# DLRM tower on one core: the last group's second gram ahead of layer 2, its own place for that gram, loads from two queues, four gram stores a tile

## The chip, the cores and the metric

The kernel runs on one core of one Trainium2 chip. The metric is the device time of one execution in microseconds; lower is better. Engines are called as in the profile: PE is TensorE, DVE is VectorE, ACT is ScalarE, POOL is GpSimd, SP is SyncE. SPq, ACTq and POOLq mark the DMA-issuing instructions of SP, ACT and POOL, which each of these engines works through in its own order with its other instructions.

## The reference

For each of 2048 samples, 26 embedding rows of 128 values are looked up and put beside one dense vector of 128 values. All pairs of these 27 vectors are multiplied to dot products, and the 351 products and the dense vector go through a tower of three layers:

```python
combined = concatenate([dense[:, None, :], e], axis=1)       # 2048 x 27 x 128
z = einsum('bfd,bgd->bfg', combined, combined)[:, iu, ju]    # the 351 pairs f < g
h = concatenate([z, dense], axis=1)                          # 479 columns
h = maximum(h @ W_top1 + b_top1, 0)                          # 512
h = maximum(h @ W_top2 + b_top2, 0)                          # 256
y = h @ W_top3                                               # 1
```

## The kernel before, in words

**Tiles and groups.** 2048 samples are 16 tiles of 128; two tiles (b = 0 and 1) make a group q, so there are 8 groups and LAST is 7. A group is finished one round late: while group q is looked up and multiplied, the three layers of group q-1 run.

**A group on PE** (`first_tile`, L556, and the loop of L574). Nine small tables are looked up by matmuls with one-hot columns (L410, 18 products a table, made from a rounded and a remainder part). The other 17 tables are gathered by POOL with one indirect DMA for each table and tile (L372), 272 in all, into `emb`; PE transposes them in five batches a tile, four of four tables and one of one (`transpose_batch`, L421), and ACT (first tile) or DVE (second tile) copies each batch from `ps_t` into `featT`. Then come the grams: 4 chunks a tile, 8 matmuls each, four samples packed into one matmul (`gram_chunk`, L446). ACT copies each chunk to `gram` (L815), where feature and packed sample share the partition: row f*4+j.

**From gram to layer 1.** The 351 pairs must become rows of `x1`, that is, partitions. SP stores the upper part of `gram` to `scratch` in DRAM (`store_gram`, L301): for each of the four packed samples j two transfers, one of 12 rows f and one of 14, from the diagonal block's first column on, so eight transfers a tile. Each run of consecutive bytes is 32 samples, 128 B. When both tiles are stored, nine transfers of three rows f each (`BLOCKS`, L64, the last has two) bring the pairs from `scratch` to `x1` (`pack_x1`, L313). `x1` has three row blocks kt of pairs and a fourth, kt = 3, for the dense columns. ACT and DVE split `x1` into a rounded and a remainder part (`split_x1`), and each layer's product is three matmuls (`split_products`, L471): four output blocks m of layer 1 (`layer1`), two of layer 2 (`layer2`), one column of scores a tile (`layer3`). ACT and DVE split the output of layer 1 (`relu1`, `split_h1`), ACT makes the output of layer 2 (`relu2`), and `copy_scores` takes the scores.

**The last group** has no next group to hide its layers in, and is written out by hand (L601 to L633). Its features of the second tile go to `feat_last` with a sample's features side by side, padded to 32, so that its gram (`last_gram_chunk`, L458) has a sample's rows on 26 partitions; ACT and DVE copy two of the four packed samples each to `last_gram` (L817, L657), which lies over the first 26 partitions of `gram`, the buffer that the first tile's stores read; both engines wait for those stores first. Transfers from `last_gram` straight to `x1` need no DRAM: three on SP (kt = 0), three on ACT (kt = 1), three on POOL (kt = 2). The first tile of the last group still goes through DRAM, with `pack_x1(LAST, 1)`: nine transfers on SP. The layers of the last group use plain fp32 matmuls, one tile at a time, with `w1_last` and `w2_last` (`last_layer1`, `last_layer2`, `last_layer3`), loaded over the lookup tables once these are used up (L341).

**Order at the end.** Each engine works through its own list, and semaphores are the only ties. PE's list: `first_tile(LAST)`; layers 1 and 2 of group LAST-1 with two transpose batches among them; layer 3; layer 1 of the last group's first tile; the last transpose batch (i = 4); the second tile's four gram chunks; layer 2 of the first tile; the dense block of layer 1 of the second tile; layer 3 of the first; the rest of the second. SP's list: eight stores, then nine loads of the first tile, then three loads of the second, then the output. In the trace a plain fp32 matmul shows as two MATMUL records.

Of the kernel before, what the change touches and what calls it, by code (L numbers as in the profile page):

```python
# [75 lines left out]
STORES = [(0, 12), (12, PAIR_G - 12)]  # L76
N_STORES = PACK * len(STORES)

# [27 lines left out]
def build(nc, dense_t, ids, ids_t, tables, w1, w2, b2, w3, scratch, out):  # L106
# [10 lines left out]
    with ctx:  # L117
# [27 lines left out]
        last_gram = gram_all[0:PAIR_G, :].rearrange("f (g s) -> f g s", g=PAIR_G)  # L145
        with ExitStack() as ctx2:
            w1_last = under("w1_last", [128, KT1, HIDDEN1])
            w2_last = under("w2_last", [128, M1, HIDDEN2])
            h1_last = under("h1_last", [128, M1, GCOLS])
            feat_last = under("feat_last", [128, TILE, ROWS])  # L150
        table_high = sb("table_high", [OH_PARTS, N_ONEHOT, OH_ROWS * DIM], fp32r)
# [67 lines left out]
        last_x1_packed = [sem(f"last_x1_packed{kt}") for kt in range(PAIR_KT)]  # L219
# [44 lines left out]

        def last_block(f, kt, row):

            n, g = block_size(f)
            return x1[row:row + n * g, kt, tile_cols(1)], last_gram[f:f + n, f:PAIR_G, :]
# [5 lines left out]
        last_h1_banks = [ps[:, 0:TILE] for ps in ps_m + ps_t]  # L274
        last_h2_banks = [ps_g[1][:, m * CHUNK // 2, :] for m in range(M2)]
        last_y = ps_g[0][:, 0, 0:SLOTS]
# [14 lines left out]
        @block.sync  # L291
        def _(sp):
            sp.dma_start(ids_all[:, :, :].rearrange("p t f -> p (t f)"), ids_v).then_inc(ids_loaded, 16)
            for i in range(N_ONEHOT):
                src = tables[ONEHOT_TABLES[i]].rearrange("(p k) d -> p (k d)", k=OH_ROWS)
                for p in (slice(0, LOAD_PARTS), slice(LOAD_PARTS, OH_PARTS)):
                    sp.dma_start(table_raw[p, i, :], src[p, :]).then_inc(table_loaded[i], 16)
            for n, (src, raw, _, _) in enumerate(weights):
                sp.dma_start(raw[:, :, :], src).then_inc(weights_loaded[n], 16)

            def store_gram(q, b):  # L301

                sp.wait_ge(gram_copied, CHUNKS * (SLOTS * q + b + 1))
                if q > 1:

                    sp.wait_ge(x1_packed, 16 * N_MOVES * (q - 1))
                for j in range(PACK):
                    for f, n in STORES:
                        sp.dma_start(scratch[q % 2, f:f + n, f:PAIR_G, b * TILE + j * GMM:b * TILE + (j + 1) * GMM],  # L309
                                     gram[f * PACK + j:(f + n - 1) * PACK + j + 1:PACK, j, f:PAIR_G, :])\  # L310
                            .then_inc(gram_stored[b], 16)

            def pack_x1(q, tiles):  # L313
# [4 lines left out]
                for b in range(tiles):  # L318
                    sp.wait_ge(gram_stored[b], 16 * N_STORES * (q + 1))
                for f, kt, row in BLOCKS:  # L320
                    n, g = block_size(f)
                    cols = slice(0, tiles * TILE)
                    sp.dma_start(x1[row:row + n * g, kt, cols], scratch[q % 2, f:f + n, f:PAIR_G, cols])\  # L323
                        .then_inc(x1_packed, 16)

            def load_dense(q):

                sp.wait_ge(dense_copied, q)
                sp.wait_ge(dense_high, q)
                sp.wait_ge(dense_low, q)  # L330
                sp.dma_start(x1[:, PAIR_KT, :], dense_t[:, q * GCOLS:(q + 1) * GCOLS]).then_inc(dense_loaded, 16)

            for q in range(LAST):
                store_gram(q, 0)
                load_dense(q + 1)
                store_gram(q, 1)
                pack_x1(q, SLOTS)


            sp.wait_ge(onehot_used, HALVES * GROUPS)  # L340
            sp.dma_start(w1_last[:, :, :], weights[0][0]).then_inc(last_weights_loaded, 16)  # L341
            sp.dma_start(w2_last[:, :, :], weights[1][0]).then_inc(last_weights_loaded, 16)
            store_gram(LAST, 0)
            pack_x1(LAST, 1)
            sp.wait_ge(last_gram_copied[0], CHUNKS)
            sp.wait_ge(last_gram_copied[1], CHUNKS)
            for move in KT_BLOCKS[0]:
                sp.dma_start(*last_block(*move)).then_inc(last_x1_packed[0], 16)

            sp.wait_ge(y_copied, GROUPS)  # L350
            sp.dma_start(out_v, y[:, :]).then_inc(out_stored, 16)
            sp.wait_ge(out_stored, 16)

        @block.gpsimd
        def _(pool):
# [22 lines left out]
            pool.wait_ge(x1_low_made, LAST)  # L378
            pool.wait_ge(last_gram_copied[0], CHUNKS)
            pool.wait_ge(last_gram_copied[1], CHUNKS)  # L380
            for move in KT_BLOCKS[2]:
                pool.dma_start(*last_block(*move)).then_inc(last_x1_packed[2], 16)  # L382

        @block.tensor
        def _(pe):
# [126 lines left out]
            def layer3(u):  # L512
# [3 lines left out]
                for b in range(SLOTS):  # L516
                    for kt in range(M2):
                        last = nc.tensor.matmul(ps_y[:, b:b + 1], h2[:, kt, tile_cols(b)], w3_sb[:, kt:kt + 1],  # L518
                                                start=(kt == 0), stop=(kt == M2 - 1))
                last.then_inc(y_made, 1)  # L520

            def last_layer1(b, kts):

                for kt in kts:
                    if kt < PAIR_KT and b == 1:
                        pe.wait_ge(last_x1_packed[kt], 16 * len(KT_BLOCKS[kt]))
# [7 lines left out]
            def last_layer2(b):  # L534
                for kt in range(M1):
                    if b == 0:
                        pe.wait_ge(last_h1_odd, kt + 1)
                    elif kt % 2 == 0:
                        pe.wait_ge(last_h1_even, kt // 2 + 1)
                    else:  # L540
                        pe.wait_ge(last_h1_odd, M1 + kt // 2 + 1)
# [6 lines left out]
            def last_layer3(b):  # L548
                pe.wait_ge(last_h2_even, b + 1)
                pe.wait_ge(last_h2_odd, b + 1)  # L550
                for kt in range(M2):
                    last = nc.tensor.matmul(last_y[:, b:b + 1], h2[:, kt, tile_cols(b)], w3_sb[:, kt:kt + 1],
# [3 lines left out]
            def first_tile(q):  # L556

                products_and_transposes(q)
                if q > 1:
                    layer3(q - 2)  # L560
# [75 lines left out]
        def _(dve):  # L636
# [20 lines left out]
            def copy_last_gram(c):  # L657
                dve.wait_ge(gram_made, SLOTS * CHUNKS * LAST + CHUNKS + c + 1)
                if c == 0:

                    dve.wait_ge(gram_stored[0], 16 * N_STORES * GROUPS)
# [78 lines left out]
            def last_relu1(b, m):  # L740
                dve.wait_ge(last_h1_made, b * M1 + m + 1)
                nc.vector.tensor_scalar(h1_last[:, m, tile_cols(b)], last_h1_banks[m], 0.0, None, op0=ALU.max)\
                    .then_inc(last_h1_odd, 1)
# [8 lines left out]
            dve.wait_ge(vectors_loaded, 32)  # L752
            for b in range(SLOTS):
                if b == 1:
                    for m in range(1, M1, 2):
                        last_relu1(b, m)
# [5 lines left out]
        def _(act):  # L762
# [46 lines left out]
            def copy_gram(q, b, c):  # L809
                act.wait_ge(gram_made, CHUNKS * (SLOTS * q + b) + c + 1)  # L810
                if c == 0 and (q, b) != (0, 0):

                    act.wait_ge(gram_stored[1 - b], 16 * N_STORES * (q + b))
# [3 lines left out]
            def copy_last_gram(c):  # L817
                act.wait_ge(gram_made, SLOTS * CHUNKS * LAST + CHUNKS + c + 1)
                if c == 0:
                    act.wait_ge(gram_stored[0], 16 * N_STORES * GROUPS)  # L820
# [12 lines left out]
            def relu1(u):  # L833
                for m in range(M1):
# [50 lines left out]
            relu1(LAST - 1)  # L885
            relu2(LAST - 1)
            copy_scores(LAST - 1)
# [11 lines left out]
            for move in KT_BLOCKS[1]:  # L899
                act.dma_start(*last_block(*move)).then_inc(last_x1_packed[1], 16)  # L900
            for b in range(SLOTS):
                for m in range(0, M1, 2) if b == 1 else []:
# [6 lines left out]
            act.wait_ge(y_made, GROUPS)  # L909
            nc.scalar.activation(y[:, SLOTS * LAST:], last_y, ACT.Copy).then_inc(y_copied, 1)  # L910
# [49 lines left out]
```

## Time and profile before

| | us |
|---|---|
| median of 3 runs | 394.92 |
| lowest and highest of the 3 | 390.42, 395.36 |
| the profiled execution | 393.65 |
| its span, first to last instruction | 391.8 |
| PE busy / POOL / DVE / ACT in the span | 360.8 / 261.4 / 226.2 / 155.3 |
| mean granted clock of PE, as a share of full | 0.974 |

The profiled execution is 1.85 us longer than its span. A window row shows busy time by engine, the number of instructions in parentheses, then the granted PE clock (1.00 is 2.4 GHz, 0.50 is 1.2 GHz), the mean busy share of the DMA engines and their GB/s. A timeline row shows start, duration, engine, line, operation, what is written and read, and in brackets the idle time before it with what ended it; consecutive instructions of a kind are merged (x4). The chain is the work that ended last, followed back from the last instruction.

### The profile page before, as it was taken

The page shows a single profiled execution, that of the slowest core. Times are in us where ns is not written, and L with a number is a line of the kernel's source. Part 1 is how long each engine was busy: PE and PEld are TensorE (multiplying, and loading weights), DVE is VectorE, ACT ScalarE, POOL GpSimd, SP SyncE. Part 2 cuts the span into 40 slices and gives each one's busy share as a digit, 9 for nine tenths or more (in the row PEclk, how much of TensorE's full clock was granted, in tenths as well). Part 3 has the DMA queues.
Part 4 walks back from the last instruction along what each step waited for, and adds up shares of the span by engine and source line. Part 5 has one row for each costly group of instructions (what it writes and reads, how often), then busy time and mean ns, then how long its engine had stood idle before and what let it go on. Part 6 is the DMA issues. An engine that isn't in the chain of part 4 may idle for free.

```text
span 391.8 us, 7670 instructions
## 1 busy us (share of the span) xinstructions
PE 360.8 (92%) x3184; PEld 354.8 (91%) x3184; DVE 226.2 (58%) x199; ACT 155.3 (40%) x266; POOL 261.4 (67%) x282
## 2 busy tenths in 40 slices
PE   1987889998999999999999999999999999993967
PEld 0876789998999999999999999999999999993857
DVE  5997289623991469434981489245953399241310
ACT  3876663342433442343334243344334333423111
POOL 5777777777777777777777777777777777710010
PEclk9999969999999999999999999999999999996997
DMA  8994243314232323223331423233332323620010
GB/s 203 246 280 127 59 90 82 95 47 95 66 95 70 68 75 89 86 62 84 71 102 55 90 60 84 86 71 78 78 92 58 92 68 93 219 53 20 2 20 1
DMA packets 50126, 34.39 MB, mean 88 GB/s; under 512 B 38009, under 2 KB 43574, under 8 KB 50093
## 3 DMA queue, kind: packets, MB, share of 16 engines
q1 hardware_dynamic: 40262, 15.68, 17.2%
q0 software_dynamic: 8864, 17.91, 16.3%
q8 instruction: 25, 0.41, 0.4%
q10 hardware_dynamic: 967, 0.33, 0.4%
q14 instruction: 8, 0.07, 0.1%
HBM read 29.79 MB, written 3.91 MB: 86 GB/s over the span
## 4 chain that ended last, share of the span: by engine, by line
PE 70%; POOL 16%; issue 6%; DMA 4%; SPq 3%; DVE 1%; ACT 0%
PE ps_g L410 26%; PE ps_g L453 18%; POOL emb L372 16%; PE ps_t L428 6%; PE ps_m L472 4%; PE ps_m L474 4%; PE ps_m L473 4%; PE ps_g L467 2%; PE ps_m L389 2%; SPq L309 2%; PE ps_m L529 1%; SPq L323 1%; DMA x<-gram 1%; PE ps_m L518 1%; PE ps_t L529 1%
## 5 line engine op out<-in xcount | busy, mean ns | idle before, releaser
L372 POOL DMA_INDIRECT emb<-in_tbl_dram,ids_all x272 | 258.7, 951 | 84.8 <-issue 80.8
L644 DVE TENSOR_TENSOR onehot<-ps_m,row_id 128x2048 fp32r<-128x2048 f32 x72 | 159.9, 2281 | 22.1 <-PE ps_m L389 22.1
L410 PE MATMUL ps_g<-onehot,table_high 125*128 125x256 f32 x576 | 142.9, 289 | 6.4 <-DVE table_low L703 3.2
L410 PE MATMUL ps_g<-onehot,table_low 125*128 125x256 f32 x576 | 138.6, 281 | 0.0
L410 PEld LDWEIGHTS ps_g<-onehot,table_high 125*128 125x128 f32 x576 | 110.3, 191 | 8.0 <-issue 6.7
L410 PEld LDWEIGHTS ps_g<-onehot,table_low 125*128 125x128 f32 x576 | 110.4, 192 | 0.0
L453 PE MATMUL ps_g<-featT 128*104 128x104 f32 x960 | 94.8, 258 | 1.9 <-DVE featT L655 1.6
L453 PEld LDWEIGHTS ps_g<-featT 128*104 128x104 f32 x960 | 93.1, 175 | 2.5 <-DVE featT L655 1.8
L815 ACT ACTIVATE gram<-ps_g 104x832 f32<-104x832 f32 x60 | 51.8, 863 | 47.6 <-PE ps_g L453 46.2
L786 ACT ACTIVATE featT<-ps_g 128x512 f32<-128x512 f32 (+1 forms) x40 | 22.1, 554 | 68.6 <-PE ps_g L410 62.5
L655 DVE COPY featT<-ps_t 128x512 f32<-128x512 f32 (+1 forms) x35 | 21.2, 605 | 45.3 <-PE ps_t L428 45.3
L428 PE MATMUL ps_t<-ident,emb 128*128 128x128 f32 x272 | 43.0, 274 | 3.3 <-DVE featT L655 1.9
L428 PEld LDWEIGHTS ps_t<-ident,emb 128*128 128x128 f32 x272 | 31.9, 142 | 4.1 <-DMA emb<-in_tbl_dram,ids_all 1.9
L472 PE MATMUL ps_m<-x_high,w_high 127*128 127x256 f32 (+1 forms) x112 | 33.6, 300 | 0.0
L473 PE MATMUL ps_m<-x_low,w_high 127*128 127x256 f32 (+1 forms) x112 | 31.4, 281 | 0.0
L474 PE MATMUL ps_m<-x_high,w_low 127*128 127x256 f32 (+1 forms) x112 | 31.3, 280 | 0.0
L794 ACT ACTIVATE featT<-ps_t 128x512 f32<-128x512 f32 (+1 forms) x40 | 21.2, 532 | 25.0 <-PE ps_t L428 25.0
L389 PE MATMUL ps_m<-ids_cast,ident_r 128*128 128x256 f32 x72 | 21.7, 321 | 6.7 <-DVE ids_cast L696 4.0
L678 DVE SCALAR_TENSOR_TENSOR h_low<-ps_m,h_high 128x256 fp32r<-128x256 f32 x28 | 11.9, 424 | 25.7 <-ACT h_high L836 24.8
L836 ACT ACTIVATE h_high<-ps_m 128x256 fp32r<-128x256 f32 x28 | 10.7, 383 | 36.1 <-PE ps_m L474 35.0
L669 DVE TENSOR_TENSOR x_low<-x,x_high 128x768 fp32r<-128x768 f32 x7 | 6.7, 958 | 27.0 <-ACT x_high L828 27.0
L382 POOL DMA_DIRECT2D x<-gram x3 | 1.9, 647 | 30.3 <-DVE gram L663 30.3
(58 smaller groups left out, 309.0 us busy)
## 6 DMA issues: line engine op xcount, KB each, us to landing
emb<-in_tbl_dram,ids_all POOLq DMA_INDIRECT x272, 2.5
table_raw<-in_tbl_dram SPq DMA_DIRECT2D x9, 448.0 KB
gram_dram<-gram SPq DMA_DIRECT2D x60, 39.0 KB
gram_dram<-gram SPq DMA_DIRECT2D x60, 24.5 KB
w_raw<-in_W_top_dram SPq DMA_DIRECT2D x1, 1024.0 KB, 20.6
w_last<-in_W_top_dram SPq DMA_DIRECT2D x1, 1024.0 KB, 5.5
x<-in_dense_t_dram SPq DMA_DIRECT2D x7, 128.0 KB, 2.4
x<-gram_dram SPq DMA_DIRECT2D x7, 78.0 KB
```

What stands on the lines that cost most here:

```text
L372: pool.indirect_dma_start(out=emb[:, slot, k, :], out_offset=None, in_=tables[GATHERED_TABLES[f]][:, :], in_offset=bass.IndirectOffsetOnAx ...
L389: nc.tensor.matmul(ps_m[i % 2][:, 0:GCOLS], ident_r[:, row:row + 1].to_broadcast([128, 128]), ids_cast[:, :], start=True, stop=True).then_ ...
L410: last = nc.tensor.matmul(onehot_rows(q, i, 1), part[:, i, r * DIM:(r + 1) * DIM], onehot[0:OH_PARTS, half % ONEHOT_BUFS, k, :], start=(r ...
L428: last = nc.tensor.transpose(ps_t[n % 2][:, k * TILE:(k + 1) * TILE], emb[:, slot, k, :], ident[:, :])
L453: last = nc.tensor.matmul(ps_g[n % 2][0:GRAM_M, k, 0:GRAM_M], featT[:, m, 0:PAIR_G, :].rearrange("d f j -> d (f j)"), featT[:, m, 1:FEATUR ...
L472: nc.tensor.matmul(out, w_high, x_high, start=first, stop=False)
L473: nc.tensor.matmul(out, w_high, x_low, start=False, stop=False)
L474: return nc.tensor.matmul(out, w_low, x_high, start=False, stop=final)
L644: nc.vector.tensor_tensor(onehot[:, half % ONEHOT_BUFS, :, :], ps_m[i % 2][:, 0:GCOLS].unsqueeze(1).to_broadcast(shape), rows.unsqueeze(2) ...
L655: nc.vector.tensor_copy(*transposed_batch(q, 1, i)).then_inc(bank_copied[n % 2], 1)
L786: nc.scalar.activation(features(SPLIT + 2 * j, n), onehot_rows(q, 2 * j, n).rearrange("d (f m j) -> d f m j", f=n, j=PACK), ACT.Copy).then ...
L815: nc.scalar.activation(dst, src, ACT.Copy).then_inc(gram_copied, 1)
```

## The change

`STORES` goes: a tile's gram is stored in four transfers, one for each packed sample, with all 26 x 26 entries instead of the upper part in two pieces. `last_gram` gets memory of its own over the used-up tables, and with it both waits for the stores ahead of its copies go. In PE's list all five transpose batches of the second tile run between the blocks of layer 1 of group LAST-1, and its gram chunks stand ahead of layer 2 of that group. Layer 3 of that group moves behind layer 1 of the last group's first tile and writes to the bank of the last scores; its scores and the last group's are copied together at the end. DVE makes both blocks of the output of layer 2 of group LAST-1 (ACT did). ACT's copies of the dense and table features (L892) move between `relu1` blocks 1 and 2. The loads of the last group's first tile are on SP for kt = 0 and 1 (six) and on POOL for kt = 2 (three), and PE waits for each kt by itself rather than for all nine. The ReLU of the first tile is shared by ACT and DVE (DVE did all four); `last_h1_banks` takes the two `ps_t` banks first.

```diff
-STORES = [(0, 12), (12, PAIR_G - 12)]
-N_STORES = PACK * len(STORES)
...
-        last_gram = gram_all[0:PAIR_G, :].rearrange("f (g s) -> f g s", g=PAIR_G)
...
+            last_gram = under("last_gram", [PAIR_G, PAIR_G, TILE])
...
+        def stored_block(q, b, j):
+            return scratch[q % 2, :, :, b * TILE + j * GMM:b * TILE + (j + 1) * GMM], gram[j:GRAM_M:PACK, j, :, :]
+        def packed_block(q, cols, f, kt, row):
+            n, g = block_size(f)
+            return x1[row:row + n * g, kt, cols], scratch[q % 2, f:f + n, f:PAIR_G, cols]
...
-        last_h1_banks = [ps[:, 0:TILE] for ps in ps_m + ps_t]
+        last_h1_banks = [ps[:, 0:TILE] for ps in ps_t + ps_m]
-        last_y = ps_g[0][:, 0, 0:SLOTS]
+        last_y = ps_g[0][:, 0, 0:2 * SLOTS]
...
                 for j in range(PACK):
-                    for f, n in STORES:
-                        sp.dma_start(scratch[q % 2, f:f + n, f:PAIR_G, b * TILE + j * GMM:b * TILE + (j + 1) * GMM],
-                                     gram[f * PACK + j:(f + n - 1) * PACK + j + 1:PACK, j, f:PAIR_G, :])\
-                            .then_inc(gram_stored[b], 16)
+                    sp.dma_start(*stored_block(q, b, j)).then_inc(gram_stored[b], 16)
...
             store_gram(LAST, 0)
-            pack_x1(LAST, 1)
+            sp.wait_ge(x1_high_made, LAST)
+            sp.wait_ge(x1_low_made, LAST)
+            sp.wait_ge(gram_stored[0], 16 * PACK * GROUPS)
+            for kt in range(PAIR_KT - 1):
+                for move in KT_BLOCKS[kt]:
+                    sp.dma_start(*packed_block(LAST, tile_cols(0), *move)).then_inc(last_x1_packed[0][kt], 16)
...
             pool.wait_ge(x1_low_made, LAST)
+            pool.wait_ge(gram_stored[0], 16 * PACK * GROUPS)
+            for move in KT_BLOCKS[PAIR_KT - 1]:
+                pool.dma_start(*packed_block(LAST, tile_cols(0), *move)).then_inc(last_x1_packed[0][PAIR_KT - 1], 16)
+
             pool.wait_ge(last_gram_copied[0], CHUNKS)
...
             def last_layer1(b, kts):
                 for kt in kts:
-                    if kt < PAIR_KT and b == 1:
-                        pe.wait_ge(last_x1_packed[kt], 16 * len(KT_BLOCKS[kt]))
+                    if kt < PAIR_KT:
+                        pe.wait_ge(last_x1_packed[b][kt], 16 * len(KT_BLOCKS[kt]))
...
             for m in range(M1):
                 layer1(LAST - 1, m)
-                if m == 1:
-                    transpose_batch(LAST, 1, 2)
-            layer2(LAST - 1)
-            transpose_batch(LAST, 1, 3)
-            layer3(LAST - 1)
-            pe.wait_ge(last_weights_loaded, 32)
-            pe.wait_ge(dense_loaded, 16 * GROUPS)
-            pe.wait_ge(x1_packed, 16 * N_MOVES * GROUPS)
-            pe.wait_ge(y_copied, LAST)
-            for bank in range(2):
-                pe.wait_ge(bank_copied[bank], bank_uses(bank, N_TILES * T_BATCHES - 1))
-            last_layer1(0, [PAIR_KT] + list(range(PAIR_KT)))
-            pe.wait_ge(last_h1_odd, M1)
-            transpose_batch(LAST, 1, 4)
+                if 2 + m < T_BATCHES:
+                    transpose_batch(LAST, 1, 2 + m)
             features_ready(LAST, 1)
             for c in range(CHUNKS):
                 last_gram_chunk(c)
+            layer2(LAST - 1)
+            pe.wait_ge(last_weights_loaded, 32)
+            pe.wait_ge(dense_loaded, 16 * GROUPS)
+            pe.wait_ge(h2_copied, M2 * LAST)
+            last_layer1(0, [PAIR_KT] + list(range(PAIR_KT)))
             pe.wait_ge(last_gram_copied[0], CHUNKS)
             pe.wait_ge(last_gram_copied[1], CHUNKS)
+            layer3(LAST - 1, last_y)
             last_layer2(0)
             last_layer1(1, [PAIR_KT])
             last_layer3(0)
...
             for m in range(M1):                      # DVE's list
                 split_h1(LAST - 1, m)
-                if m == 1:
-                    copy_transposes(LAST, 2)
-            copy_transposes(LAST, 3)
-            for m in range(M1):
-                last_relu1(0, m)
-            copy_transposes(LAST, 4)
+                if 2 + m < T_BATCHES:
+                    copy_transposes(LAST, 2 + m)
             for c in range(CHUNKS):
                 copy_last_gram(c)
             dve.wait_ge(vectors_loaded, 32)
+            for m in range(M2):
+                dve.wait_ge(h2_made, M2 * (LAST - 1) + m + 1)
+                nc.vector.tensor_scalar(h2[:, m, :], h_bank(m), b2_sb[:, m:m + 1], 0.0, op0=ALU.add, op1=ALU.max)\
+                    .then_inc(h2_copied, 1)
...
-            relu1(LAST - 1)                          # ACT's list
-            relu2(LAST - 1)
-            copy_scores(LAST - 1)
+            relu1(LAST - 1, range(2))
             act.wait_ge(onehot_used, HALVES * GROUPS)
...
+            relu1(LAST - 1, range(2, M1))
             for c in range(CHUNKS):
                 copy_last_gram(c)
```

## Rows read from the trace of the kernel before

**Rows 1.** Windows (columns above); one steady stretch and three of the end.
```profile
208.00:250.00 42.00, 42.00 (x390) 41.89 (x390) 25.67 (x20) 16.21 (x28) 31.80 (x34) 1.00 0.31 78
...
354.40:360.30 5.90, 0.06 (x2) 0.04 (x1) 0.00 (x0) 2.45 (x3) 0.00 (x0) 0.67 0.09 26
360.30:363.20 2.90, 2.90 (x13) 2.90 (x14) 0.00 (x0) 0.00 (x0) 0.00 (x0) 0.50 0.00 0
...
381.00:386.50 5.50, 5.50 (x26) 5.50 (x27) 0.29 (x1) 0.55 (x2) 0.00 (x0) 0.50 0.00 0
```

**Rows 2.** The chain of waits from 330 us on: start, length, what.
```profile
343.38 0.87 ACT gram L815
...
350.51 2.04 DMA gram_dram<-gram
...
358.22 1.88 DMA x<-gram_dram
...
366.74 7.06 PE ps_g L467 x64
...
376.19 4.74 DMA x<-gram
...
388.67 0.36 DVE h L758
```

**Rows 3.** PE's timeline from 343 us on.
```profile
343.53 0.36 PE L472 MATMUL ps_m<-x_high,w_high 127*128 127x256 f32 x1
...
349.70 0.28 PE L472 MATMUL ps_m<-h_high,w_high 128*128 128x256 f32 x1
...
352.67 0.60 PE L428 MATMUL ps_t<-ident,emb 128*128 128x128 f32 x4
353.40 1.05 PE L518 MATMUL ps_m<-w_sb,h 128*128 128x1 f32 x8
...
363.56 0.61 PE L529 MATMUL ps_m<-x,w_last 126*128 126x128 f32 x4
364.01 0.61 PE L529 MATMUL ps_t<-x,w_last 126*128 126x128 f32 x4
...
374.67 2.02 PE L543 MATMUL ps_g<-h_last,w_last 128*128 128x128 f32 x16 [0.90 <-ACT gram L822]
```

**Rows 4.** POOL's timeline: the last two gathers, batches 3 and 4 of tile 15.
```profile
342.63 1.22 POOL L372 DMA_INDIRECT emb<-in_tbl_dram,ids_all  x1 [0.30 <-issue]
344.15 0.94 POOL L372 DMA_INDIRECT emb<-in_tbl_dram,ids_all  x1 [0.30 <-PE ps_t L428]
```

**Rows 5.** The chain of waits from 84 to 125 us: a gather that PE waited for.
```profile
86.60 3.86 DMA emb<-in_tbl_dram,ids_all
```

**Rows 6.** ACT's timeline from 341 us on.
```profile
341.20 0.83 ACT L828 ACTIVATE x_high<-x 128x768 fp32r<-128x768 f32 x1
...
352.51 0.84 ACT L841 ACTIVATE h<-ps_m,b_sb 128x256 f32<-128x256 f32 x2 [2.23 <-PE ps_m L474]
...
354.58 2.36 ACT L892 ACTIVATE feat_last<-featT 128x128 f32<-128x128 f32 x2
...
374.68 3.74 ACTq L900 DMA_DIRECT2D x<-gram  x3
```

**Rows 7.** DVE's timeline from 350 us on.
```profile
350.32 0.42 DVE L678 SCALAR_TENSOR_TENSOR h_low<-ps_m,h_high 128x256 fp32r<-128x256 f32 x1 [1.00 <-ACT h_high L836]
...
366.26 0.37 DVE L655 COPY feat_last<-ps_t 128x128 f32<-128x128 f32 x1 [0.42 <-PE ps_t L428]
```

**Rows 8.** SP's timeline from 326 us on: stores, then loads.
```profile
326.60 6.21 SPq L323 DMA_DIRECT2D x<-gram_dram  x9
...
344.27 7.04 SPq L309 DMA_DIRECT2D gram_dram<-gram  x8
352.63 6.22 SPq L323 DMA_DIRECT2D x<-gram_dram  x9
```

**Rows 9.** DMA queues from 344 to 353 us: packets, MB, share of 16 engines.
```profile
q1 hardware_dynamic: 2136, 0.26, 19.1%
```

More of the change, by code:

```diff
@@ L218, in build @@
         last_weights_loaded = sem("last_weights_loaded")
-        last_x1_packed = [sem(f"last_x1_packed{kt}") for kt in range(PAIR_KT)]
+        last_x1_packed = [[sem(f"last_x1_packed{b}_{kt}") for kt in range(PAIR_KT)] for b in range(SLOTS)]
         last_h1_made = sem("last_h1_made")
@@ L307, in store_gram, with pack_x1 @@
                 for j in range(PACK):
-                    for f, n in STORES:
-                        sp.dma_start(scratch[q % 2, f:f + n, f:PAIR_G, b * TILE + j * GMM:b * TILE + (j + 1) * GMM],
-                                     gram[f * PACK + j:(f + n - 1) * PACK + j + 1:PACK, j, f:PAIR_G, :])\
-                            .then_inc(gram_stored[b], 16)
-            def pack_x1(q, tiles):
+                    sp.dma_start(*stored_block(q, b, j)).then_inc(gram_stored[b], 16)
+            def pack_x1(q):
                 if q > 0:
@@ L317, in pack_x1 @@
                     sp.wait_ge(x1_low_made, q)
[L318 to L324, printed above, removed]
+                for b in range(SLOTS):
+                    sp.wait_ge(gram_stored[b], 16 * PACK * (q + 1))
+                for move in BLOCKS:
+                    sp.dma_start(*packed_block(q, slice(0, GCOLS), *move)).then_inc(x1_packed, 16)
             def load_dense(q):
@@ L336, in _ @@
                 store_gram(q, 1)
-                pack_x1(q, SLOTS)
+                pack_x1(q)
             sp.wait_ge(onehot_used, HALVES * GROUPS)
@@ L347, in _ @@
             for move in KT_BLOCKS[0]:
-                sp.dma_start(*last_block(*move)).then_inc(last_x1_packed[0], 16)
-            sp.wait_ge(y_copied, GROUPS)
+                sp.dma_start(*last_block(*move)).then_inc(last_x1_packed[1][0], 16)
+            sp.wait_ge(y_copied, LAST)
             sp.dma_start(out_v, y[:, :]).then_inc(out_stored, 16)
@@ L381, in _ @@
             for move in KT_BLOCKS[2]:
-                pool.dma_start(*last_block(*move)).then_inc(last_x1_packed[2], 16)
+                pool.dma_start(*last_block(*move)).then_inc(last_x1_packed[1][2], 16)
         @block.tensor
@@ L510, in layer2, with layer3 @@
                     products(m, [M1 - 1]).then_inc(h2_made, 1)
-            def layer3(u):
+            def layer3(u, scores):
                 pe.wait_ge(h2_copied, M2 * (u + 1))
@@ L517, in layer3 @@
                     for kt in range(M2):
-                        last = nc.tensor.matmul(ps_y[:, b:b + 1], h2[:, kt, tile_cols(b)], w3_sb[:, kt:kt + 1],
+                        last = nc.tensor.matmul(scores[:, b:b + 1], h2[:, kt, tile_cols(b)], w3_sb[:, kt:kt + 1],
                                                 start=(kt == 0), stop=(kt == M2 - 1))
-                last.then_inc(y_made, 1)
+                return last
             def last_layer1(b, kts):
                 for kt in kts:
-                    if kt < PAIR_KT and b == 1:
-                        pe.wait_ge(last_x1_packed[kt], 16 * len(KT_BLOCKS[kt]))
+                    if kt < PAIR_KT:
+                        pe.wait_ge(last_x1_packed[b][kt], 16 * len(KT_BLOCKS[kt]))
                     n = KT_ROWS[kt]
@@ L535, in last_layer2 @@
                 for kt in range(M1):
[L536 to L541, printed above, removed]
+                    pe.wait_ge(last_h1_even if kt % 2 == 0 else last_h1_odd, M1 // 2 * b + kt // 2 + 1)
                     for m in range(M2):
@@ L551, in last_layer3 @@
                 for kt in range(M2):
-                    last = nc.tensor.matmul(last_y[:, b:b + 1], h2[:, kt, tile_cols(b)], w3_sb[:, kt:kt + 1],
+                    last = nc.tensor.matmul(last_y[:, SLOTS + b:SLOTS + b + 1], h2[:, kt, tile_cols(b)], w3_sb[:, kt:kt + 1],
                                             start=(kt == 0), stop=(kt == M2 - 1))
@@ L559, in first_tile @@
                 if q > 1:
-                    layer3(q - 2)
+                    layer3(q - 2, ps_y).then_inc(y_made, 1)
                 transpose_batch(q, 1, 0)
@@ L658, in copy_last_gram @@
                 dve.wait_ge(gram_made, SLOTS * CHUNKS * LAST + CHUNKS + c + 1)
-                if c == 0:
-                    dve.wait_ge(gram_stored[0], 16 * N_STORES * GROUPS)
                 for s in range(PACK // 2, PACK):
@@ L736, in _ @@
                 split_h1(LAST - 1, m)
-                if m == 1:
-                    copy_transposes(LAST, 2)
[L740 to L743, printed above, removed]
-            copy_transposes(LAST, 3)
-            for m in range(M1):
-                last_relu1(0, m)
-            copy_transposes(LAST, 4)
+                if 2 + m < T_BATCHES:
+                    copy_transposes(LAST, 2 + m)
             for c in range(CHUNKS):
@@ L752, in _ @@
             dve.wait_ge(vectors_loaded, 32)
+            for m in range(M2):
+                dve.wait_ge(h2_made, M2 * (LAST - 1) + m + 1)
+                nc.vector.tensor_scalar(h2[:, m, :], h_bank(m), b2_sb[:, m:m + 1], 0.0, op0=ALU.add, op1=ALU.max)\
+                    .then_inc(h2_copied, 1)
             for b in range(SLOTS):
-                if b == 1:
-                    for m in range(1, M1, 2):
-                        last_relu1(b, m)
+                for m in range(1, M1, 2):
+                    dve.wait_ge(last_h1_made, b * M1 + m + 1)
+                    nc.vector.tensor_scalar(h1_last[:, m, tile_cols(b)], last_h1_banks[m], 0.0, None, op0=ALU.max)\
+                        .then_inc(last_h1_odd, 1)
                 dve.wait_ge(last_h2_made, b * M2 + 2)
@@ L811, in copy_gram @@
                 if c == 0 and (q, b) != (0, 0):
-                    act.wait_ge(gram_stored[1 - b], 16 * N_STORES * (q + b))
+                    act.wait_ge(gram_stored[1 - b], 16 * PACK * (q + b))
                 dst, src = gram_copy(b, c)
@@ L818, in copy_last_gram @@
                 act.wait_ge(gram_made, SLOTS * CHUNKS * LAST + CHUNKS + c + 1)
-                if c == 0:
-                    act.wait_ge(gram_stored[0], 16 * N_STORES * GROUPS)
                 for s in range(PACK // 2):
@@ L831, in split_dense, with relu1 @@
                 nc.scalar.activation(x1_high[:, PAIR_KT, :], x1[:, PAIR_KT, :], ACT.Copy).then_inc(dense_high, 1)
-            def relu1(u):
-                for m in range(M1):
+            def relu1(u, blocks=range(M1)):
+                for m in blocks:
                     act.wait_ge(h1_made, M1 * u + m + 1)
@@ L899, in _ @@
             for move in KT_BLOCKS[1]:
-                act.dma_start(*last_block(*move)).then_inc(last_x1_packed[1], 16)
+                act.dma_start(*last_block(*move)).then_inc(last_x1_packed[1][1], 16)
             for b in range(SLOTS):
-                for m in range(0, M1, 2) if b == 1 else []:
+                for m in range(0, M1, 2):
                     act.wait_ge(last_h1_made, b * M1 + m + 1)
@@ L908, in _ @@
                     .then_inc(last_h2_even, 1)
-            act.wait_ge(y_made, GROUPS)
-            nc.scalar.activation(y[:, SLOTS * LAST:], last_y, ACT.Copy).then_inc(y_copied, 1)
+            act.wait_ge(y_made, LAST)
+            nc.scalar.activation(y[:, SLOTS * (LAST - 1):], last_y, ACT.Copy).then_inc(y_copied, 1)
 def w1_rows(a, b1, np):
```

## The prediction

> **What bounds the kernel now.** I read the windows first, to see which engine fills which stretch; then the chain of waits over the last 60 us; then each engine's timeline there. In the steady stretch PE is busy for all of its 42 us, at the full clock [rows 1]: nothing that the change does to SP's stores can shorten it. The end is different. Between 354.4 and 360.3 us PE works 0.06 of 5.90 us, and after that idle stretch its granted clock is 0.50, that is 1.2 GHz, for 2.90 us; it is 0.50 again from 381.0 to 386.5 [rows 1]. The chain says what PE lacks [rows 2]: from the last copy of the first tile's gram (343.38) it goes through eight stores, their landing (2.04), nine loads and their landing (1.88) to layer 1 of that tile at 360.3. Only then comes the second tile's gram (7.06), and behind it, with nothing left to cover it, the transfers to `x1` (the last landing 4.74). So the end is two waits for transfers in a row, each with too little PE work beside it. The change moves 10 us of PE work (gram 7.06, layer 2 of group LAST-1) to where they cover both.
>
> **PE's list after, step by step.** Layer 1 of group LAST-1 starts at 343.53 as before; its four blocks with one transpose batch last to 349.70, 6.17 [rows 3]. Two more batches stand in it now, at most 0.60 each by the row of one [rows 3], so PE could begin the gram by 350.9 at the latest. Two things could make it wait longer.
>
> The gathers: batch 3's last starts at 342.63 for 1.22, batch 4's at 344.15 for 0.94 [rows 4]. The slowest landing that PE waited for took 3.86 [rows 5]: 347.7 and 349.0 with it. Transpose 3 would come at about 346.9 and 4 at 348.8; the bounds are 0 and 0.8, and since 3.86 was the exception I take 0.
>
> The feature copies: they now stand on ACT between the ReLUs of blocks 1 and 2. Block 1 is done at about 346.8 (half of 6.17 after the start, with its batch); ReLU 0.42 (half of the pair of 0.84, the same shape), the two copies 2.36, ReLU of block 2 0.42 [rows 6] give 350.1 with signalling; behind it DVE splits block 2 (0.42) and only then copies batch 4 (0.37) [rows 7]: 350.9. So the gram starts at about **351.1**; the bound above is another microsecond, if DVE's earlier copies queue there too.
>
> Gram 7.06 [rows 2] to 358.2. Layer 2, 349.70 to 352.67, is 2.97 [rows 3]: 361.2. Next is a new wait: layer 1 of the last group uses the `ps_m` banks, so PE waits until DVE has made both blocks of `h2`. No row has this form on DVE; ACT's pair took 0.84 [rows 6]. Half of it, the second block alone, is the lower bound, twice it the upper; I take 0.84: 362.0. DVE is free by then, since its gram copies end 0.90 after PE's last gram matmul, by the wait of layer 2 behind them [rows 3].
>
> The rest of the end, all at the clock of 2.4 GHz: four plain matmuls of layer 1 take 0.45 there (363.56 to 364.01) [rows 3]. First tile, eight such: 3.6, 365.6. Layer 3 of group LAST-1, 1.05: 366.7; it covers the first tile's ReLUs. Layer 2, 2.02 [rows 3]: 368.7. Dense block of the second tile 0.9: 369.6. Layer 3 of the first tile, half of 1.05: 370.1. Three pair blocks, 2.7: 372.8. Layer 2 and its wait for the last ReLU, 2.02 + 0.2: 375.0. From that matmul's end to the span's end it is 391.8 - 388.67 = 3.1 as before [rows 2]: **378.2**, which is 13.6 less. The same from the other side: 5.84 of idle time, half of 2.90 and 5.50 at the lower clock (4.2), about 2.8 until the landing at 380.93 and 0.90 ahead of layer 2 come to 13.7.
>
> **What has to be hidden, and what hides it.** Stores: 7.04 for eight is 0.88 each [rows 8]; four end at 347.8, landed at 349.8 with the 2.04. SP's six loads at 6.22 / 9 = 0.69 end at 354.0 [rows 8] and land at 355.9, or 358.7 with the worst landing of 4.74. PE wants kt = 0 at 362.9, after the dense block: 4 to 7 us of cover by gram and layer 2. POOL's three, even at ACT's 1.25 each (3.74 for three [rows 6]) and 4.74, land by 358.3; POOL has nothing else queued but the second tile's three. Second tile: copied at 359.1; SP's three land by 365.9, ACT's, issued until 362.8, by 367.6; PE wants them at 370.1 to 371.9. ACT's issuing holds its ReLUs until 362.8, but these are due at 365. The weights wait and the shared ReLU cost nothing here; if layer 3 did not cover that ReLU it would be 0.4.
>
> The larger stores also run in the seven groups before. A tile has 26 x 26 x 4 = 2704 runs of 128 B in place of 4 x (12 x 26 + 14 x 14) = 2032, 1.33 times as many. In the stretch with one tile's stores 2136 packets took 19.1% of the engines [rows 9], about 13 ns of one engine each: the engines idle between SP's issues, so fewer, larger stores should be over sooner. A denser burst can however delay gathers, and at 86.6 us PE did wait 3.86 for one while stores ran [rows 5]. Once PE has shifted it does not pay again; bounds are a gain of 1 and a loss of 1.3 (a third of 3.86); I take a loss of 0.5.
>
> The Trainium skill, DMA: Bandwidth & Descriptors, Specifications, speaks against this edit: below 512 B per piece a DMA engine reads, modifies and writes, so more short pieces should lengthen the stores. By it the store would grow from 8.3 (344.27 to 352.55) to 11.0; no row here shows the size effect by itself.
>
> The sum is 13.6 - 0.5 = 13.1. The profiled execution took 393.65, which is 1.27 below the median; 393.65 - 13.1 = **380.5**.
>
> **The rivals.** *Late first-tile loads.* If the stores' time goes with the packets, 8.3 x 1.33 = 11.0, they land at 355.3, the six loads are issued by 359.4 and land by 364.2 with 4.74. PE then waits 1.3 at 362.9, and if the clock falls after it as it did at 360.3, 1.45 more: 383.3. Against it stand the idle engines [rows 9]. The Trainium skill, DMA: Bandwidth & Descriptors, section Why a DMA increments its semaphore by 16 and not by 1, has the number of engines divide the outer dimension; by that a load of three rows would run on three engines and land late like this. No row here shows engines singly.
>
> *The clock falls at the new waits* (0.2 at 350.9, 0.84 at 361.2) and stays at 1.2 GHz to the end: the 12.8 us of matmuls from 362.0 on take twice as long, 393.3, no change. For it: 0.50 after 5.84 of idle time. Against it: layer 2 at 374.67 ran at full speed after a wait of 0.90 [rows 3].
>
> *The stores become the bound of every group, and the kernel slower.* The path is store, load, split of `x1`, layer 1. In group LAST-1 the loads are issued by 332.8 and land about 334.7; ACT splits at 341.20 [rows 6, 8], so 6.5 us are spare. Only past that would PE wait, in seven groups. To be 8 us slower it must lose 13.1 + 8 = 21, 3.0 a group: the store of a tile would have to take 8.3 + 9.5 = 17.8, more than twice as long for 1.33 times the packets. Then 402.
>
> *More comes back*: the shorter stores ease the gathers in the first 110 us and DVE's copies come earlier: 377.
>
> **How the numbers follow.** Forecast 0.72 (378.5 to 383), late loads 0.13, clock 0.06, slower 0.03, more 0.06. The range, 376.5 to 386, holds the forecast, late loads and most of the last case, and allows for the spread of the runs shown (390.42 to 395.36). About 2% (8 us) is what a measurement of this kernel can tell from no change. Faster by over 2% are the forecast, late loads and the last case, 0.91, less 0.03 for spread; same: the clock and that spread; slower: the stores.
>
> **What would show it.** Right: the gram's first matmul near 351 and layer 2 behind it without an idle stretch of PE over 1.1 us from 343 to 376; granted clock 1.00 in all of it; SP with four stores a tile; layer 1 of both last tiles released by PE's own order or DVE, not by a transfer. Wrong: a wait of layer 1 for a transfer from `gram_dram` near 363 or from `last_gram` near 370, windows of 0.50 after 362, steady groups longer than before, or a first layer 1 of group LAST-1 later than 344.5.

## The result, and the profile after

The changed kernel takes **378.81 us** (378.29 to 379.31 over four runs), the kernel before 394.14 beside it: a ratio of 0.9626, 95% interval 0.9557 to 0.9695. Measured once more, beside the runs of experiments 6 to 8, it was 378.16, ratio 0.9654 (0.9626 to 0.9681). The forecast was 380.5. The profiled execution took 379.23 with a span of 377.2, 14.6 less than before.

The windows of the changed kernel (columns as in [rows 1]): the steady stretch, layer 1 of group LAST-1, gram and layer 2, the wait for `h2`, layer 1 of the last group, its rest.

```profile
208.00:250.00 42.00, 42.00 (x391) 41.89 (x390) 25.66 (x20) 16.24 (x28) 31.64 (x35) 1.00 0.35 82
...
343.70:350.60 6.90, 6.89 (x60) 6.68 (x57) 4.20 (x6) 4.14 (x6) 1.25 (x2) 1.00 0.42 72
350.60:361.00 10.40, 9.80 (x88) 9.63 (x88) 4.13 (x12) 3.06 (x9) 3.22 (x6) 1.00 0.08 21
361.00:362.30 1.30, 0.57 (x5) 0.60 (x6) 0.58 (x2) 0.00 (x0) 0.44 (x1) 1.00 0.41 52
362.30:368.00 5.70, 5.70 (x53) 5.70 (x53) 0.58 (x2) 0.56 (x2) 0.00 (x0) 1.00 0.08 20
368.00:372.20 4.20, 4.20 (x40) 4.20 (x40) 0.64 (x2) 0.79 (x3) 0.00 (x0) 1.00 0.00 0
```

In the kernel before, PE stood idle for 5.84 us ahead of layer 1 of the last group, as its timeline says in brackets:

```profile
360.29 1.20 PE L529 MATMUL ps_m<-x,w_last 128*128 128x128 f32 x4 [5.84 <-DMA x<-gram_dram]
```

That wait is gone, and so are the two stretches of [rows 1] at a granted clock of 0.50: each of these windows is at 1.00. The steady stretch is what it was. PE's waits from 340 us to the end (who waited, for whom, us, times, longest) are all of them short, and none is for a transfer:

```profile
PE ps_t L541 <- DVE h L741: 0.8, 1, 0.8
PE ps_g L479 <- issue: 0.5, 1, 0.5
PE ps_g L559 <- DVE h L749: 0.5, 1, 0.5
```

The profile puts the second of them, ahead of the gram, down to no engine ("issue"). DVE's timeline names what ended just before: its copy of transpose batch 4, over at 351.03, which the gram at 351.13 reads.

```profile
350.67 0.36 DVE L654 COPY feat_last<-ps_t 128x128 f32<-128x128 f32 x1
```

The chain that ended last, which before ran through SP's stores and loads [rows 2], now stays on PE from the first tile's gram to the scores, but for two short pieces of DVE and that wait:

```profile
350.59 0.55 issue
351.13 7.04 PE ps_g L479 x64
...
360.71 0.89 DVE h L741 x2
...
365.54 0.79 PE ps_g L530 x8
366.32 1.89 PE ps_g L550 x16
...
374.06 0.36 DVE h L749
```

SP's timeline shows what lies beside it, to be held against [rows 8]: four stores, six loads of the first tile, three of the second.

```profile
344.42 3.87 SPq L314 DMA_DIRECT2D gram_dram<-gram  x4
350.52 4.06 SPq L351 DMA_DIRECT2D x<-gram_dram  x6
359.05 2.85 SPq L356 DMA_DIRECT2D x<-last_gram  x3
```

### The profile page after: what moved, and what is told of

Same layout as the page of the kernel before. It is cut to its first block, busy times and chain, and to the rows that moved or that the text cites. A ratio compares the mean times of both kernels' runs of the same rounds, so it can differ in the third digit from the quotient of the medians.

```text
span 377.2 us, 7605 instructions
## 1 busy us (share of the span) xinstructions
PE 355.5 (94%) x3184; PEld 350.3 (93%) x3184; DVE 226.6 (60%) x199; ACT 155.2 (41%) x265; POOL 263.3 (70%) x285
## 3 DMA queue, kind: packets, MB, share of 16 engines
q0 software_dynamic: 9024, 17.98, 18.3%
## 4 chain that ended last, share of the span: by engine, by line
PE 75%; POOL 17%; issue 6%; DMA 2%; DVE 0%; ACT 0%; DVEq 0%
PE ps_g L422 27%; PE ps_g L465 19%; POOL emb L380 17%; PE ps_t L440 6%; PE ps_m L484 5%; PE ps_m L486 5%; PE ps_m L485 5%; PE ps_g L479 2%; PE ps_m L401 2%; PE ps_m L530 1%; DMA emb<-in_tbl_dram,ids_all 1%; PE ps_t L541 1%; PE ps_g L550 1%; PE ps_m L541 1%; DMA ids_all<-in_ids_dram 1%
## 5 line engine op out<-in xcount | busy, mean ns | idle before, releaser
L825 ACT ACTIVATE h_high<-ps_m 128x256 fp32r<-128x256 f32 x28 | 10.8, 386 | 34.8 <-PE ps_m L486 34.8
L485 PEld LDWEIGHTS ps_m<-x_low,w_high 127*128 127x128 f32 (+1 forms) x112 | 21.4, 191 | 0.0
```

Source lines behind the costliest of these rows:

```text
L485: nc.tensor.matmul(out, w_high, x_low, start=False, stop=False)
```

## The experiments

Theory: the order of PE's list carries the gain, since it puts gram and layer 2 beside both transfers. Rival: the transfers carry it, with fewer stores, a second queue and a place of their own.

**1. The order alone.** The changed kernel with all of the old transfers (code is cut at the dots):

```diff
-                    sp.dma_start(*stored_block(q, b, j)).then_inc(gram_stored[b], 16)
+                    for f, n in STORES: ...                      # eight a tile
...
-            last_gram = under("last_gram", [PAIR_G, PAIR_G, TILE])
+        last_gram = gram_all[0:PAIR_G, :].rearrange("f (g s) -> f g s", g=PAIR_G)
...
+                    act.wait_ge(gram_stored[0], 16 * N_STORES * GROUPS)   # DVE too
...
+            for move in BLOCKS: ...                              # nine loads on SP
...
+            pe.wait_ge(x1_packed, 16 * N_MOVES * GROUPS)
```

Expected: 

> The changed kernel with the transfers of the kernel before: eight stores a tile, the second tile's gram copied over the gram buffer (with its waits), the first tile's nine loads all on SP, one wait for all nine. Theory (PE's order carries the gain): eight stores land at 352.6, nine loads are issued by 358.8 and land between 360.7 and 363.6; PE wants them at 361.7, so 0 to 2 us are lost against the changed kernel's 378.8: 378.8 to 381. Rival (fewer stores, two queues and the free place carry the gain): most of the 15 us is lost, 390 or more.

Measured 378.26 beside 392.53, ratio 0.9636 (0.9611 to 0.9661): as much as the whole change. SP's eight stores and nine loads are back:

```profile
343.46 7.01 SPq L318 DMA_DIRECT2D gram_dram<-gram  x8
351.79 6.22 SPq L356 DMA_DIRECT2D x<-gram_dram  x9
358.11 2.73 SPq L361 DMA_DIRECT2D x<-gram  x3
```

Yet PE's waits from 340 us on are the same three (two are shown), and layer 1 starts when DVE's `h2` is ready:

```profile
PE ps_t L543 <- DVE h L746: 0.9, 1, 0.9
PE ps_g L481 <- issue: 0.6, 1, 0.6
```

The loads, issued until 358.0, are there when PE wants them at 360.9; this case sits at the favourable end of its range of 0 to 2 us. The rival falls for the changed order. The order is itself several moves (PE's list, `h2` on DVE, ACT's copies, the banks); which of them the gain needs was not run apart.

**2. Everything but the order.** The kernel before with four stores, own place, SP and POOL for the first tile's loads, and a wait for each kt.

Expected: 

> The kernel before, its order on PE, DVE and ACT kept, with everything else of the change: four stores a tile, own place for the second tile's gram, the first tile's loads on SP and POOL with a wait for each kt. Theory (order): the stores land 2 us sooner and SP issues three loads fewer (2 us), so layer 1 of the last group starts up to 4.3 us sooner, and part of a half-speed stretch (1.4) may go: 388.5 to 391 beside 394.1. The wait for the second tile's transfers stays. Rival: 379 to 382.

Measured 384.10, ratio 0.9778 (0.9751 to 0.9805): 8.4 less than the 392.53 beside it. That lies between the two expectations: more than the theory's 388.5 to 391, short of the rival's 379 to 382. PE's timeline: layer 1 of the first tile starts at 355.11, held by the copy of the scores and not by a load; the second tile's blocks still wait for their transfer, and start slowly.

```profile
355.11 0.68 PE L540 MATMUL ps_m<-x,w_last 128*128 128x128 f32 x4 [0.42 <-ACT y L851]
...
360.14 7.04 PE L478 MATMUL ps_g<-feat_last 128*122 128x104 f32 x64 [0.51 <-DVE feat_last L665]
...
372.17 0.61 PE L563 MATMUL ps_g<-w_sb,h 128*128 128x1 f32 x4 [1.17 <-ACT h L912]
373.78 1.22 PE L540 MATMUL ps_m<-x,w_last 127*128 127x128 f32 x4 [1.00 <-DMA x<-last_gram]
```

So 5.2 us come from an earlier layer 1 (355.11 for 360.29), 1.4 from its running at the full clock: the gram starts at 360.14 for 366.74. From the gram to the end it is 22.96 us instead of 25.06, another 2.1: the last transfer lands in 4.14 instead of 4.74, and after the wait for it the clock is 0.50 for 2.8 us only (windows of this kernel), not for all of 381.0 to 386.5 as in [rows 1]:

```profile
373.70:376.50 2.80, 2.72 (x13) 2.73 (x13) 0.00 (x0) 0.00 (x0) 0.00 (x0) 0.50 0.00 0
376.50:381.00 4.50, 3.94 (x33) 3.69 (x32) 0.93 (x3) 0.92 (x3) 0.00 (x0) 0.98 0.00 0
```

Why the clock came back sooner is not shown. What I had missed is the per-kt wait: the dense block need not wait for any load. Two runs take the four stores and the rest apart.

**3. Four stores alone, in the old order.**

```diff
-STORES = [(0, 12), (12, PAIR_G - 12)]
+N_STORES = PACK
+                    sp.dma_start(scratch[q % 2, :, :, b * TILE + j * GMM:b * TILE + (j + 1) * GMM],
+                                 gram[j:GRAM_M:PACK, j, :, :]).then_inc(gram_stored[b], 16)
```

Expected: 

> The kernel before with four stores of the whole square in place of eight, nothing else. Theory: in the old order the chain from gram to layer 1 is bare, so the 2.2 us by which the stores land sooner come off the end: layer 1 of the last group at 358.1 instead of 360.3, 2.2 less than before; up to 1.4 more if the clock holds over the shorter idle stretch: 389 to 390.4 beside 392.5. Rival (the stores are worth nothing in any order): 392.5.

Measured 390.11 beside 392.42, ratio 0.9934 (0.9912 to 0.9955): 2.3, in the expected range. PE's wait ahead of layer 1 is shorter by 1.4 (5.84 before). The clock did not hold over it: the stretch behind it is at 0.52 for 5.05 us (2.90 at 0.50 before), while the last low stretch is shorter (4.0 us at 0.57, 5.5 at 0.50 before).

```profile
PE ps_m L526 <- DMA x<-gram_dram: 4.4, 1, 4.4
```

**4. Two queues and a wait for each kt alone, in the old order.** Eight stores, shared buffer.

```diff
-            pack_x1(LAST, 1)
+            for kt in range(PAIR_KT - 1): ...        # six on SP; the three of kt = 2 on POOL
...
-            pe.wait_ge(x1_packed, 16 * N_MOVES * GROUPS)
...
+                    if kt < PAIR_KT:
+                        pe.wait_ge((last_x1_packed if b else first_x1_packed)[kt], 16 * len(KT_BLOCKS[kt]))
```

Expected: 

> The kernel before with the first tile's loads on SP (six) and POOL (three) and a wait of PE for each kt, eight stores, shared buffer. Theory: the dense block no longer waits for all nine loads and can start at 354.9; kt = 0 lands near 356.6, kt = 1 and 2 near 358.7, so layer 1 ends near 360 instead of 365.3, with no stretch at the lower clock ahead of the gram: 4 to 6 less than before, 386.5 to 388.5 beside 392.5; together with the four stores this would make up the 8.4 of the second run. Rival (issuing from two queues saves issue time only, 2 us): 390.5.

Measured 385.92, ratio 0.9833 (0.9796 to 0.9869): 6.5, a little more than expected. In PE's timeline the wait of 5.84 is now two short ones among the blocks, and the clock holds there (1.00 from 354 to 361 us):

```profile
354.36 0.68 PE L543 MATMUL ps_m<-x,w_last 128*128 128x128 f32 x4 [0.42 <-ACT y L859]
354.88 0.61 PE L543 MATMUL ps_t<-x,w_last 128*128 128x128 f32 x4
356.14 0.71 PE L543 MATMUL ps_m<-x,w_last 127*128 127x128 f32 x4 [0.65 <-DMA x<-gram_dram]
...
357.96 0.71 PE L543 MATMUL ps_m<-x,w_last 126*128 126x128 f32 x4 [0.67 <-DMA x<-gram_dram]
```

2.3 and 6.5 make 8.8, near the 8.4 of both together. The place of its own is not needed for that sum; it was not run alone. Nor were the second queue and the split wait run apart. An estimate for the split: with one wait for all loads layer 1 could not start before 357.96, and in run 2 it takes 4.2 us to the next transpose batch, so that batch would come at 362.15; here it comes at 360.40. The split is worth some 1.8 us of the 6.5, more if the clock had fallen.

**5. Eight stores, the rest as changed.**

Expected: 

> The changed kernel with eight stores a tile again, upper part only; all else kept. Theory (stores are hidden behind gram and layer 2): landing moves from 350.5 to 352.6, the six loads land by 359 to 361, PE wants them at 362: 0 to 0.3 us more than 378.8, and no wait of layer 1 for a transfer. Rival (the shorter store chain is worth its 2 us): 381.

Measured 378.80 beside 392.53, ratio 0.9643 (0.9617 to 0.9668). The 2.3 us of run 3 are not there in the new order: SP's six loads start at 353.10 instead of 350.52, and no wait of PE for a transfer appears.

**6 and 7. How much is to spare.** Each store issued twice, then three times, the further ones to memory that nobody reads:

```diff
+                    for r in range(2):               # 3 in the other run
+                        dst, src = stored_block(q, b, j)
+                        if r > 0:
+                            dst = scratch[2 * r + q % 2, :, :, b * TILE + j * GMM:b * TILE + (j + 1) * GMM]
+                        sp.dma_start(dst, src).then_inc(gram_stored[b], 16)
```

Expected, twice: 

> The changed kernel with each of the four stores issued twice in every group, the second time to memory that nobody reads: eight stores of 84.5 KB a tile. Theory (the transfers are hidden with some us to spare): the last stores land at 354.3, the first tile's loads between 360.3 and 363.1, wanted from 362.2 on; in the steady groups the gram buffer comes free at 311.6, wanted at 312.1: 0 to 1 more than the changed kernel. Rival (bytes of the stores sit on the path of every group): 4 us a tile, over 20 more.

Expected, three times: 

> The same with each store issued three times, twelve a tile. Theory: now the spare time is used up twice over. In the steady groups the gram buffer comes free at 315.5 instead of the 312.1 at which ACT wants it, about 3 us in each of seven groups; at the end the loads land between 364 and 367, wanted at 362.6, 1.5 to 4.4 more and perhaps 1.4 at the lower clock: 22 to 27 more than the changed kernel. Rival (stores hidden wherever they are): no change.

Twice: 378.41 beside 378.16, ratios 0.9648 (0.9621 to 0.9676) and 0.9654: no cost. Three times: 396.50 (two executions), ratio 1.0108 (1.0066 to 1.0150), 18.3 more than the changed kernel and some 1% slower than before. The place of the loss was right, its size was less than the 22 to 27 expected: ACT's waits and PE's say that the gram buffer, not yet stored, holds the copies in each of seven groups.

```profile
ACT gram L810 <- DMA gram_dram<-gram: 26.6, 7, 6.6
```

```profile
PE ps_g L469 <- ACT gram L810: 14.3, 7, 4.6
```

ACT loses 3.8 a group, PE 2.0. The first tile's last gram starts at 353.23 instead of 337.63, 15.6 later; from there to the end it is 40.2 instead of 39.6 us, so the end lost 0.6, not the 1.5 to 4.4 that I expected. At the end PE now waits for a load for the first time in the new order:

```profile
PE ps_t L545 <- DMA x<-gram_dram: 0.2, 1, 0.2
```

The bound of my third rival exists, but it is the gram buffer and not the split of `x1` that is reached first, and far sooner: the rival wanted 17.8 us for a tile's stores to lose 8 us to the kernel before; here they take 12.4 (360.02 to 372.43).

**8. Filling the two waits.** In the changed kernel DVE copies transpose batch 4 ahead of its split of block 2, and PE runs the two blocks in the `ps_t` banks before it waits for `h2`:

```diff
+            last_layer1(0, [PAIR_KT] + list(range(PAIR_KT)), range(2))
             pe.wait_ge(h2_copied, M2 * LAST)
-            last_layer1(0, [PAIR_KT] + list(range(PAIR_KT)))
+            last_layer1(0, [PAIR_KT] + list(range(PAIR_KT)), range(2, M1))
...
+                copy_transposes(LAST, 2 + m)             # m = 0, 1, after split_h1(m)
+            copy_transposes(LAST, 4)
+            for m in range(2, M1):
+                split_h1(LAST - 1, m)
```

Expected: 

> The changed kernel with its two remaining waits filled: DVE copies transpose batch 4 before it splits block 2 of layer 1, and PE runs the two blocks of the last group's layer 1 that lie in the transposes' banks ahead of the wait for h2. Theory (PE's list alone sets the end): 0.55 and 0.79 us go, less what other waits take back: 1.1 to 1.3 below 378.8, so 377.6. Rival (something just behind PE, ACT's feature copies, the loads or ReLUs, takes the place of the waits): 378.4 to 378.8.

Measured 377.05, ratio 0.9610 (0.9588 to 0.9631). Its profiled execution, 379.21, was the longest of its six, so the kernel ran once more beside the changed one.

Expected: 

> The kernel of the first run with both waits of PE filled, beside the changed kernel on one chip. Theory (PE's list alone sets the end): 1.1 to 1.3 less than the changed kernel. Rival (other waits take their place): 0 to 0.4 less.

Measured 376.52 beside 378.16: ratios to the kernel before 0.9609 (0.9581 to 0.9636) and 0.9654 (0.9626 to 0.9681). 1.6 less by the medians; the intervals still overlap. PE's timeline of this second run goes on from layer 2 into layer 1:

```profile
358.91 0.28 PE L486 MATMUL ps_m<-h_high,w_low 128*128 128x256 f32 x1
359.03 1.95 PE L541 MATMUL ps_t<-x,w_last 128*128 128x128 f32 x16
360.81 1.95 PE L541 MATMUL ps_m<-x,w_last 128*128 128x128 f32 x16
```

Of PE's waits past 340 us only the 0.5 ahead of the last scores is left. This is the best version run.

**All runs from one point on.** What precedes the end differs by some 3 us between executions (last section). Counted from PE's first matmul of layer 1 of group LAST-1 to the end of the span, which leaves that out, and with it run 7's loss in the seven groups, the profiled executions are:

| kernel | us |
|---|---|
| before | 48.27 |
| changed, two executions | 33.51, 33.56 |
| 1, order alone | 33.67 |
| 2, everything but the order | 39.33 |
| 3, four stores alone | 46.35 |
| 4, two queues and split wait alone | 41.24 |
| 5, eight stores | 33.51 |
| 6 and 7, stores twice and three times | 33.52, 34.12 |
| 8, both waits filled, two executions | 31.79, 31.78 |

The order alone brings 14.60 of the 14.76 us. In the old order, 1.92 of run 3 and 7.03 of run 4 make 8.95, and run 2 has 8.94. Filling the waits brings 1.7 to 1.8, more than the 1.1 to 1.3 expected.

## Why the prediction was right

**The mechanism** was the forecast's: run 1 has it with the order alone, and the signs it named are there (gram at 351.13 for a predicted 351.1, behind ACT's feature copies and DVE as forecast; no wait of PE over 1.1 us; clock 1.00; no layer 1 released by a transfer).

**The sum** gave 1.5 too little (13.1 for 14.6 of the span). No run shows the 0.5 taken off for the gathers. Layer 1 of group LAST-1 starts 0.16 later than before; PE's wait for the gather of [rows 5] was 1.47 in place of 1.00. But when the changed kernel ran again it had no such wait and started at 342.14: the wait comes and goes with four stores and with eight (last section), and says nothing of the stores. Layer 1 of the last group starts at 361.73 (362.0 in the working, 362.5 with the 0.5), which makes up half of the 1.5: the 0.5, and the gram, 7.06 as a row but 6.82 from start to start. `h2` on DVE took 0.88 for the pair (0.84). The other half, too, is terms taken as a row's whole duration. The duration of a row of PE reaches past the start of the next row: layer 3 starts at 365.37 and lasts 0.95, but layer 2 starts at 366.19. From start to start layer 3 costs 0.82 (1.05 taken), layer 2 1.86 (2.02), layer 3 of the first tile 0.36 (0.5), the last layer 2 with its wait 1.96 (2.22). These sum to 0.8.

**What hides the transfers.** The stores landed at 350.5 (predicted 349.8): four take 3.87 here, 0.97 each. In runs 2 and 3 four take 3.54, the 0.88 predicted, and land later after the last issue (2.8 and 3.4, not 2.04). Counted from layer 1 of group LAST-1, the first tile's loads start 6.8 us after it in the changed kernel, 9.6 in run 5 and 10.8 in run 6, both without a loss, and 13.2 in run 7, where PE waits 0.2 for one. So the cover was about 6 us, inside the 4 to 7 of the working. *Late first-tile loads* did not come. Its premise, a store growing with its packets to 11.0, was wrong: with 1.33 times the packets a tile's four stores, from the first issue to the loads behind them, take 6.0 to 7.0 us in the six profiled executions that have them (6.1 in the changed kernel), against 8.3. The Trainium skill, DMA: Bandwidth & Descriptors, Specifications, has a DMA engine read, modify and write below 512 B. No view shows the reading and writing back. The number of pieces of 128 B does count here: with eight issues, 2.66 times the pieces took 10.0 us (run 6, 343.51 to 353.54) for the 8.3 to 8.9 of runs 1, 4 and 5. But going from eight issues to four took off more than the added pieces cost.

**The gap in the working.** I costed four stores and two queues at nothing because the new order hides them, which runs 1 and 5 bear out. I did not say that in the old order the same edits are worth 8.4 us. Both cure the wait for the first tile's transfers, and the order cures the second tile's too, for which run 2 still waits. So the gains do not add: alone they are 14.3 and 8.4, together 14.4 to 15.3.

**The other rivals.** The clock did not fall at the new waits of 0.55 and 0.79. The stores did not become the bound of the groups; run 7 shows where they would. *More comes back* is not seen: layer 1 of group LAST-1 starts no earlier than the spread allows.

## What to carry to other kernels

A wait at the end of a kernel that goes through transfers can be removed by moving independent work of the bound engine in front of it. Once the work covered the transfer here, making the transfer cheaper was worth nothing, so decide on the order first and then test what the other edits still bring. A wait split by block is worth having where nothing covers it: the first block may need no transfer at all. In a sum along one engine take the distance from start to start, not the duration of a row. And compare two variants from a point that both share, so that the spread ahead of it drops out.

## What the runs showed that I had not expected

Executions of one kernel differ by 2.7 us ahead of anything changed. In the two runs of experiment 8, the same code on two chips, PE's first matmul of layer 1 of group LAST-1 starts at 345.41 and at 342.72, and from there to the end it takes 31.8 both times:

```profile
345.41 0.36 PE L484 MATMUL ps_m<-x_high,w_high 127*128 127x256 f32 x1
```

```profile
342.72 0.36 PE L484 MATMUL ps_m<-x_high,w_high 127*128 127x256 f32 x1
```

The windows say that it is lost early: from 40 to 110 us PE works 64.40 in the one and 65.96 in the other, at a granted clock of 0.95 and 0.98; from 110 on it works about the same.

```profile
40.00:110.00 70.00, 64.40 (x575) 63.33 (x576) 42.27 (x37) 30.81 (x50) 52.87 (x57) 0.95 0.36 81
110.00:340.00 230.00, 230.00 (x2121) 229.45 (x2121) 140.01 (x107) 85.88 (x150) 173.99 (x184) 1.00 0.35 82
```

```profile
40.00:110.00 70.00, 65.96 (x602) 64.92 (x603) 45.22 (x38) 31.01 (x51) 53.03 (x56) 0.98 0.36 84
110.00:340.00 230.00, 229.97 (x2124) 229.05 (x2123) 137.36 (x106) 86.94 (x152) 174.36 (x183) 1.00 0.34 85
```

PE's timelines put most of it down to one gather near 90 us, for which PE waits 1.85 in the first run and 0.26 in the second:

```profile
90.83 0.66 PE L440 MATMUL ps_t<-ident,emb 128*128 128x128 f32 x4 [1.85 <-DMA emb<-in_tbl_dram,ids_all]
```

```profile
91.14 0.33 PE L440 MATMUL ps_t<-ident,emb 128*128 128x128 f32 x1 [0.26 <-DMA emb<-in_tbl_dram,ids_all]
```

That is 1.6 of the 2.7. After the longer wait the clock fell as well, to 0.69 in the mean from 90 to 95 us, where the second run has 1.00. Near 90 us the kernel before waits 1.00, run 4 1.66 (its clock stayed at 1.00) and the changed kernel 1.47 and, the second time, not at all; runs 1, 2, 3 and 5 do not wait there. So the wait comes with four stores a tile and with eight, and on one chip both with and without it. Why that gather is late was not tried.
